# Two row groups turned together, the last class copy in two pieces, fewer waits on TensorE, and a third ScalarE column in two of the ten-chunk tables of a DLRM tower

## The chip, the cores and the metric

The kernel runs on one core of one Trainium2 chip. The metric is the device time of one execution in microseconds, the median of several runs. Engines are named as the profile names them: PE is TensorE (PEld its weight loads), DVE is VectorE, ACT is ScalarE, POOL is GpSimd, SP is SyncE, which issues the plain transfers.

## The reference

The kernel computes the interaction layer and the top network of a recommender, in fp32, for 512 samples:

```python
e = stack([tbl_n[ids[:, n]] for n in range(26)], axis=1)     # 512 x 26 x 128
combined = concatenate([dense[:, None, :], e], axis=1)       # 512 x 27 x 128
pairs = einsum('bfd,bgd->bfg', combined, combined)[:, iu0, iu1]   # 351 products per sample
h = concatenate([dense, pairs, dense], axis=1)               # 512 x 607
h = maximum(h @ W_top1 + b_top1, 0)                          # 512
h = maximum(h @ W_top2 + b_top2, 0)                          # 256
y = h @ W_top3                                               # 512 x 1
```

Ten of the tables are small (1000 or 1250 rows), the others have up to 125000 rows.

## The kernel before

The 512 samples are four tiles of 128. `feat` holds, for every sample, its 27 features as columns of 128 values; everything up to it is the lookup, everything after it the tower.

**The hot stage.** The ten small tables (`ONE_HOT`, numbered q = 0 to 9 in this order) are looked up by a matmul with a one-hot matrix, for all 512 samples at once. A table is padded to chunks of 128 rows: q = 0 to 4 have 8 chunks, q = 5 to 9 have 10. Each chunk is two matmuls with 512 columns, one with the high part of the table (`table_hi`, line 258), one with the rest (`table_lo`, line 259). ScalarE makes the high part of a whole table in one copy (`split_hi`, line 390). VectorE makes the low part chunk by chunk (`split_lo`, line 487) and, just behind each piece, that chunk's one-hot matrix (`make_hot`, line 497). The last chunks of a table, `ACT_CHUNKS[q]` of them, get their one-hot matrix from ScalarE in two steps (|id - row| on line 401, then 1 - that, cut at zero, on line 407), and their low part is one last piece on VectorE. `split_lo` of table q waits for `split_hi` of table q; `split_hi(q + 2)` stands in ScalarE's order behind the ScalarE columns of table q + 1:

```python
for q in range(NQ):
    make_hot(q + 1); split_hi(q + 2)      # where they exist
    if q % 2 == 1 or q == NQ - 1: keep_classes(q)
    keep_rows(FIRST_FILL[q])
```

One-hot matrices of VectorE have nine buffers, those of ScalarE four. After every second table ScalarE copies two tables' results from PSUM into `feat` (`keep_classes`, line 420).

**Gathered rows.** The other 16 features are gathered by GpSimd, one indirect transfer for each tile and feature, 64 in all, tile after tile. They come as rows and are turned by TensorE four features at a time (`turn_rows`, line 271), through two PSUM buffers that ScalarE empties into `feat` (`keep_rows`, line 429). A group is named (tile, group); there are 16. `FIRST_FILL`, `MID_FILL` and `FILL` say between which other work of TensorE each group is turned; ScalarE follows the same lists. (3, 3) is the last.

**The tower.** For each tile t TensorE makes all pair products, a small product for each sample (`gram_products`, line 285, two halves of 64 samples, two passes each, so 128 passes a half). VectorE transposes them out of PSUM and packs the 351 used ones (`pack`, lines 507 and 517). TensorE turns the packed pairs (`turn_pairs`, line 296), VectorE copies them (`keep_pairs`, line 524), then follow layer 1 (line 311 for the dense part, 320 for the pairs), layer 2 (333) and layer 3 (340). The order on TensorE is written out by hand: layer 1 and 2 of tile t - 1 stand between the halves of the pair products of tile t, then `FILL[t][0]`, `turn_pairs(t)`, layer 3 of t - 1, `FILL[t][1]`; `FILL[t - 1][2]` stands just before the pair products of tile t. Tile 0 has no earlier tile to fill with: after its products stand group (2, 0), two dense parts of layer 1, and `turn_pairs(0)`. In the first stretch of the kernel TensorE turns the identity 24 times (`warm_up`, line 347).

`w1x`, the sum of the two weight blocks that see `dense`, is made by VectorE once, before table 9 (line 556); it is first read by `layer1_dense(0, 0)`.

Of the kernel before, what the change touches and what calls it, by code (L numbers as in the profile page):

```python
# [4 lines left out]
BATCH, DIM = 512, 128  # L5
TABLES = 26
FEATURES = TABLES + 1
P = 128
# [12 lines left out]
TABLE_RING, HI_RING, LO_RING = 4, 3, 2  # L21
HOT_RING, ACT_RING = 9, 4

ACT_CHUNKS = [1, 1, 2, 1, 2, 2, 2, 2, 2, 2]

ID_BATCHES = [(0, 1), (1, 4), (4, len(ONE_HOT))]

# [7 lines left out]


MID_FILL = [(1, 3)]
FILL = [([(2, 0)], [], []), ([(2, 1), (2, 2)], [(2, 3)], []), ([(3, 0), (3, 1)], [(3, 2)], [(3, 3)]), ([], [], [])]


WARM_UP = 24
GRAM_BLOCKS = [(0, 16), (16, 32)]


# [23 lines left out]
def dlrm_tower_kernel(nc, dense, ids, hot_ids, tables, w_dense, w_pairs, b1, w2, b2, w3, out):  # L68
    f32, i32, i16, f32r = mybir.dt.float32, mybir.dt.int32, mybir.dt.int16, mybir.dt.float32r
    ALU, ACT = mybir.AluOpType, mybir.ActivationFunctionType  # L70

    with ExitStack() as ctx:
# [12 lines left out]
        NQ = len(ONE_HOT)  # L85
# [73 lines left out]
        def pieces_before(q):  # L159
            return sum(len(pieces(n)) for n in range(q))  # L160

        def act_chunks_before(q):
            return sum(ACT_CHUNKS[:q])

        def dve_chunks(q):
            return chunks(q) - ACT_CHUNKS[q]

        def dve_chunks_before(q):
            return chunks_before(q) - act_chunks_before(q)
# [66 lines left out]
        def _(pe):  # L236
# [7 lines left out]
            def hot_products(q):  # L244
                if q >= 4 and q % 2 == 0:
                    pe.wait_ge(hot_feat_ready, 1 + (q - 2) // 2)
                for k in range(chunks(q)):
                    if k <= dve_chunks(q):
                        pe.wait_ge(lo_ready, pieces_before(q) + k + 1)
                    if k < dve_chunks(q):  # L250
                        at = dve_chunks_before(q) + k
                        pe.wait_ge(hot_ready, at + 1)
                        moving = hot[:, at % HOT_RING, :]
                    else:
                        at = act_chunks_before(q) + k - dve_chunks(q)
                        pe.wait_ge(act_hot_ready, at + 1)
                        moving = act_hot[:, at % ACT_RING, :]
                    nc.tensor.matmul(hot_ps[:, q % 4, :], table_hi[:, q % HI_RING, k, :], moving, start=k == 0, stop=False)  # L258
                    nc.tensor.matmul(hot_ps[:, q % 4, :], table_lo[:, q % LO_RING, k, :], moving,  # L259
                                     start=False, stop=k == chunks(q) - 1).then_inc(hot_used, 1)  # L260

            def turn_rows(groups):
                for t, g in groups:
                    n = t * NG + g
                    pe.wait_ge(gathered[t][g], 16 * len(GROUPS[g]))
                    if n == 0:
                        pe.wait_ge(hot_feat_ready, 1)
                    if n >= 2:
                        pe.wait_ge(feat_ready, n - 1)
                    for s, c in enumerate(GROUPS[g]):  # L270
                        last = nc.tensor.transpose(rows_ps[:, n % 2, s, :], rows[:, t, c - GATHER0, :], ident[:, :])  # L271
                    last.then_inc(rows_turned, 1)

            def gram_products(t, first, end):
                if first == 0:
                    pe.wait_ge(feat_ready, (t + 1) * NG)
                    if t == 0:
                        pe.wait_ge(hot_feat_ready, 1 + (NQ + 1) // 2)
                        pe.wait_ge(spare_zero, 1)
                    if t >= 1:  # L280
                        pe.wait_ge(gram_ready, t)
                for i in range(first, end):
                    for j in range(4):
                        b = t * P + 32 * j + i
                        last = nc.tensor.matmul(gram_ps[32 * j:32 * j + STAT, i, 0:MOVING],  # L285
                                                flat_feat[:, b * SLOTS:b * SLOTS + STAT], feat[:, b, 0:MOVING],
                                                start=True, stop=True)
                if end == P // 4:
                    last.then_inc(gram_done, 1)

            def turn_pairs(t):
                pe.wait_ge(packed, t + 1)
                if t >= 1:
                    pe.wait_ge(pairs_ready, t)
                for n in range(PAIR_TILES):
                    last = nc.tensor.transpose(turn_ps[0:PAIR_ROWS, n, :],  # L296
                                               pairs[:, n * PAIR_ROWS:(n + 1) * PAIR_ROWS], ident[:, :])
                last.then_inc(pairs_turned, 1)

            def layer1_dense(t, m):  # L300
                if t == 0 and m == 0:
                    pe.wait_ge(w1_in, 48)
                    pe.wait_ge(w1x_ready, 1)
                    pe.wait_ge(dense_t_ready, 1)
                if t >= 1 and m == 0:
                    pe.wait_ge(h2_odd, t)
                if t >= 1 and m == 1:
                    pe.wait_ge(h1_odd, 2 * t)
                if m >= 2:
                    pe.wait_ge(h1_odd if m % 2 else h1_even, 2 * t + 1)  # L310
                nc.tensor.matmul(h1_ps[m], w1x[:, m * P:(m + 1) * P], dense_t[:, t * P:(t + 1) * P],  # L311
                                 start=True, stop=False)
# [24 lines left out]
            def layer3(t):  # L337
# [3 lines left out]
                                            start=k == 0, stop=k == H2C - 1)  # L341
                last.then_inc(y_done, 1)

            def warm_up():
                pe.wait_ge(ident_ready, 1)
                for n in range(WARM_UP):
                    nc.tensor.transpose(out_ps[:, n % 4, :], ident[:, :], ident[:, :])

            warm_up()
            for q in range(NQ):  # L350
# [8 lines left out]
            turn_rows(FILL[0][0])  # L359
            layer1_dense(0, 0)  # L360
            layer1_dense(0, 1)
            turn_pairs(0)
            turn_rows(FILL[0][1])
            for t in range(1, TILES):
                layer1(t - 1, 0, with_dense=t > 1)
# [18 lines left out]
        def _(act):  # L384
# [31 lines left out]
            def keep_classes(q):  # L416

                act.wait_ge(hot_used, chunks_before(q + 1))
                first = q - q % 2
                nc.scalar.copy(feat[:, 0:BATCH, 1 + first:2 + q],  # L420
                               hot_ps[:, first % 4:q % 4 + 1, :].rearrange("d s b -> d b s")
                               ).then_inc(hot_feat_ready, 1)

            def keep_rows(groups):
                for t, g in groups:
# [55 lines left out]
        def _(dve):  # L481
# [8 lines left out]
            def make_hot(q, first, end):  # L490
                if first == 0:
                    dve.wait_ge(hot_ids_in[id_batch(q)], 16)
                for k in range(first, end):
                    n = dve_chunks_before(q) + k
                    if n >= HOT_RING:
                        dve.wait_ge(hot_used, used_dve[n - HOT_RING])
                    nc.vector.tensor_scalar(hot[:, n % HOT_RING, :], hot_ids_sb[:, q, :],  # L497
                                            row_no[:, counts.index(chunks(q)), k:k + 1], None, ALU.is_equal
                                            ).then_inc(hot_ready, 1)

            def pack(t):
                dve.wait_ge(gram_done, t + 1)

                for part, c0 in ((0, HALF), (FEATURES, 0)):
                    if part:
                        dve.wait_ge(half_ready, t + 1)
                    nc.vector.transpose(gram[:, :, part:part + STAT],  # L507
                                        gram_ps[:, :, c0:c0 + HALF].rearrange("p i c -> p c i")
                                        ).then_inc(gram_ready if part else half_ready, 1)
                dve.wait_ge(gram_ready, t + 1)  # L510
                if t >= 1:
                    dve.wait_ge(pairs_turned, t)
                at = 0
                for first, step, cols in RECTS:
                    g = gram[:, :, :]
                    src = bass.AP(g.tensor, g.offset + first, [list(g.ap[0]), [step, HALF], [1, cols]])
                    last = nc.vector.tensor_copy(  # L517
                        pairs[:, at:at + HALF * cols].rearrange("p (r k) -> p r k", r=HALF), src)
                    at += HALF * cols
                last.then_inc(packed, 1)  # L520
# [30 lines left out]
                if piece >= 1:  # L551
                    make_hot(0, piece + 2, min(piece + 3, dve_chunks(0)))
            for q in range(1, NQ):
                if q == NQ - 1:
                    dve.wait_ge(w1_in, 48)
                    nc.vector.tensor_tensor(w1x[:, :], w1d[:, 0, :], w1d[:, 1, :], ALU.add).then_inc(w1x_ready, 1)
                for piece in range(len(pieces(q))):
                    split_lo(q, piece)
                    make_hot(q, piece, min(piece + 1, dve_chunks(q)))
            pack(0)  # L560
            keep_pairs(0)
            for t in range(1, TILES):
# [46 lines left out]
```

## Time and profile before

| | |
|---|---|
| median of 3 runs | 112.88 us (111.85 to 113.15) |
| the profiled execution | 111.03 us |
| span in its trace | 109.2 us, so 1.83 us lie around it |
| TensorE busy | 99.6 us (91%), granted clock full in all slices |
| VectorE, ScalarE, GpSimd busy | 63.8, 58.5, 63.9 us |
| hot stage on TensorE | 7.12 to 56.62 us |

Start times and durations in the rows further down are us from the start of the span. TensorE's busy share is near its limit everywhere, but a busy TensorE may be one whose matmuls follow each other slowly, so the starts of the matmuls and the chain of waits are read beside it.

### The profile page before, as it was taken

Reading aid. Unit: us, or ns where it says so; the run is one execution under the profiler, and the core shown is the slowest. Engines: PE = TensorE matmul, PEld = TensorE weight load, DVE = VectorE, ACT = ScalarE, POOL = GpSimd, SP = SyncE. Lnnn points to the kernel's source line nnn. Section 1 sums busy time; section 2 is a strip of 40 time slices with the busy share of each in tenths; the row PEclk is TensorE's granted clock in tenths of the full one; section 3 lists DMA queues with packets and bytes.
Section 4 is the critical chain, followed back from the end, with each engine's and each line's share of the span. In section 5 each row is a group of like instructions: output and inputs, shape, how many; then the busy total and the mean of one; then the engine's idle time right before and its main releaser. Section 6 shows DMA issues by size and latency. Waiting matters only on the chain.

```text
span 109.2 us, 3599 instructions
## 1 busy us (share of the span) xinstructions
PE 99.6 (91%) x1516; PEld 78.8 (72%) x1516; DVE 63.8 (58%) x196; ACT 58.5 (54%) x85; POOL 63.9 (58%) x71
## 2 busy tenths in 40 slices
PE   4999999999999999999987658999999997987992
PEld 4976457755777887867556547989888986976990
DVE  4098999999999999999920072017111721054111
ACT  4076698999999999999323221104601183110220
POOL 2777777777777776877777767777777200000000
PEclk9999999999999999999999999999999999999999
DMA  1599999667564999222122222222211200000000
GB/s 29 189 369 360 392 382 317 160 227 241 152 235 137 364 310 261 63 54 51 48 60 65 50 54 48 62 68 51 54 54 48 54 0 0 6 6 6 0 0 1
DMA packets 6350, 13.73 MB, mean 126 GB/s; under 512 B 1886, under 2 KB 3038, under 8 KB 6334
## 3 DMA queue, kind: packets, MB, share of 16 engines
q1 hardware_dynamic: 4286, 9.30, 25.2%
q0 software_dynamic: 2048, 4.20, 14.5%
q8 instruction: 12, 0.20, 0.7%
q14 instruction: 4, 0.03, 0.1%
HBM read 13.49 MB, written 0.00 MB: 124 GB/s over the span
## 4 chain that ended last, share of the span: by engine, by line
PE 85%; DVE 4%; DMA 4%; issue 4%; ACT 1%; SPq 0%; DVEq 0%
PE work_ps L258 23%; PE work_ps L259 19%; PE gram_ps L285 11%; PE work_ps L320 10%; PE work_ps L333 7%; PE rows_ps L271 6%; DMA hot_ids_sb<-hot_ids 4%; PE work_ps L311 4%; PE work_ps L340 2%; PE work_ps L296 2%; DVE hot L497 1%; DVE gram L507 1%; ACT feat L429 1%; DVE pairs L517 1%; DVE pairs_t L524 1%
## 5 line engine op out<-in xcount | busy, mean ns | idle before, releaser
L230 POOL DMA_INDIRECT rows<-tbl,ids_sb x64 | 63.1, 986 | 20.6 <-issue 19.2
L497 DVE TENSOR_SCALAR hot<-hot_ids_sb,row_no 128x512 fp32r<-128x512 int16 x73 | 36.4, 501 | 2.9 <-DMA hot_ids_sb<-hot_ids 2.9
L258 PE MATMUL work_ps<-hot,table_hi 128*128 128x512 f32 x73 | 31.5, 431 | 0.3 <-DVE table_lo L487 0.3
L259 PE MATMUL work_ps<-hot,table_lo 128*128 128x512 f32 x73 | 28.8, 394 | 0.0
L487 DVE TENSOR_TENSOR table_lo<-table,table_hi 128x128 fp32r<-128x128 f32 (+1 forms) x83 | 23.2, 289 | 0.5 <-ACT table_hi L390 0.5
L258 PEld LDWEIGHTS work_ps<-hot,table_hi 128*128 128x128 f32 x73 | 13.7, 187 | 12.1 <-issue 9.0
L285 PE MATMUL gram_ps<-feat 128*32 128x26 f32 x1024 | 12.9, 194 | 3.1 <-issue 1.9
L429 ACT COPY feat<-rows_ps 128x512 f32<-128x512 f32 x16 | 11.1, 718 | 7.8 <-PE rows_ps L271 7.8
L390 ACT CAST table_hi<-table 128x1280 fp32r<-128x1280 f32 (+2 forms) x11 | 11.7, 1062 | 6.2 <-DMA table<-tbl 6.2
L529 DVE TENSOR_SCALAR h<-work_ps,b_sb 128x128 f32<-128x128 f32 x8 | 2.8, 351 | 20.7 <-PE work_ps L320 20.7
L285 PEld LDWEIGHTS gram_ps<-feat 128*32 128x32 f32 x1024 | 10.9, 109 | 5.5 <-issue 3.4
L259 PEld LDWEIGHTS work_ps<-hot,table_lo 128*128 128x128 f32 x73 | 13.8, 189 | 1.3
L320 PE MATMUL work_ps<-pairs_t,w1p 117*128 117x128 f32 x96 | 13.3, 276 | 0.7 <-DVE pairs_t L524 0.7
L320 PEld LDWEIGHTS work_ps<-pairs_t,w1p 117*128 117x128 f32 x96 | 11.9, 191 | 0.8 <-DVE pairs_t L524 0.8
L401 ACT ACTIVATE distance<-hot_ids_sb,minus_row_no 128x512 f32<-128x512 int16 x17 | 12.3, 723 | 0.2
L507 DVE STREAM_TRANSPOSE gram<-gram_ps 128x416 f32<-128x416 f32 x8 | 4.9, 617 | 12.6 <-PE gram_ps L285 12.5
L407 ACT ACTIVATE act_hot<-distance 128x512 fp32r<-128x512 f32 x17 | 10.8, 633 | 0.5
L436 ACT ACTIVATE h<-work_ps,b_sb 128x128 f32<-128x128 f32 x8 | 2.9, 367 | 14.5 <-PE work_ps L320 14.5
L420 ACT COPY feat<-work_ps 128x1024 f32<-128x1024 f32 x5 | 7.5, 1508 | 3.7 <-PE work_ps L259 3.7
L271 PE MATMUL rows_ps<-ident,rows 128*128 128x128 f32 x64 | 9.3, 275 | 0.1
L333 PE MATMUL work_ps<-h,w_sb 128*128 128x128 f32 x64 | 8.4, 282 | 1.0 <-issue 1.0
L333 PEld LDWEIGHTS work_ps<-h,w_sb 128*128 128x128 f32 x64 | 7.6, 191 | 1.3 <-issue 1.2
(35 smaller groups left out, 71.4 us busy)
## 6 DMA issues: line engine op xcount, KB each, us to landing
table<-tbl SPq DMA_DIRECT2D x5, 640.0 KB, 4.4
table<-tbl SPq DMA_DIRECT2D x4, 512.0 KB, 8.6
rows<-tbl,ids_sb POOLq DMA_INDIRECT x64, 3.8
hot_ids_sb<-hot_ids SPq DMA_DIRECT2D x1, 768.0 KB, 10.4
w1p<-w_pairs SPq DMA_DIRECT2D x1, 702.0 KB
table<-tbl SPq DMA_DIRECT2D x2, 256.0 KB, 4.6
w1d<-w_dense SPq DMA_DIRECT2D x1, 512.0 KB
w_sb<-w SPq DMA_DIRECT2D x1, 512.0 KB, 8.7
```

What stands on the lines that cost most here:

```text
L230: nc.gpsimd.indirect_dma_start(rows[:, t, c - GATHER0, :], None, tables[f - 1], bass.IndirectOffsetOnAxis(ap=ids_sb[:, t, f - 1:f], axis=0 ...
L258: nc.tensor.matmul(hot_ps[:, q % 4, :], table_hi[:, q % HI_RING, k, :], moving, start=k == 0, stop=False)
L259: nc.tensor.matmul(hot_ps[:, q % 4, :], table_lo[:, q % LO_RING, k, :], moving, start=False, stop=k == chunks(q) - 1).then_inc(hot_used, 1)
L271: last = nc.tensor.transpose(rows_ps[:, n % 2, s, :], rows[:, t, c - GATHER0, :], ident[:, :])
L285: last = nc.tensor.matmul(gram_ps[32 * j:32 * j + STAT, i, 0:MOVING], flat_feat[:, b * SLOTS:b * SLOTS + STAT], feat[:, b, 0:MOVING], star ...
L320: last = nc.tensor.matmul(h1_ps[m], w1p[:, n, m * P:(m + 1) * P], pairs_t[:, n, :], start=False, stop=n == PAIR_TILES - 1)
L333: last = nc.tensor.matmul(h2_ps[m], w2_sb[:, k, m * P:(m + 1) * P], h1[:, k, :], start=k == 0, stop=k == H1C - 1)
L390: nc.scalar.copy(table_hi[:, q % HI_RING, first:end, :], table[:, q % TABLE_RING, first:end, :]).then_inc(hi_ready, 1)
L401: nc.scalar.activation(distance[:, :], hot_ids_sb[:, q, :], ACT.Abs, bias=minus_row_no[:, counts.index(chunks(q)), k:k + 1]).then_inc(dist ...
L429: nc.scalar.copy(feat[:, t * P:(t + 1) * P, c0:c0 + k], rows_ps[:, n % 2, 0:k, :].rearrange("d s b -> d b s")).then_inc(feat_ready, 1)
L487: nc.vector.tensor_tensor(table_lo[:, q % LO_RING, first:end, :], table[:, q % TABLE_RING, first:end, :], table_hi[:, q % HI_RING, first:e ...
L497: nc.vector.tensor_scalar(hot[:, n % HOT_RING, :], hot_ids_sb[:, q, :], row_no[:, counts.index(chunks(q)), k:k + 1], None, ALU.is_equal).t ...
```

## The change

Six edits:

- `ACT_CHUNKS` of q = 6 and q = 8 go from 2 to 3: one chunk of each passes from VectorE to ScalarE.
- `w1x` is made after all of VectorE's hot work and not before table 9.
- For q of 1 and more, TensorE waits for `lo_ready` only at the first ScalarE chunk of a table; on VectorE's chunks the wait for the one-hot matrix is left, which is made behind the low part.
- The last `keep_classes` copies tile 0's samples first and the other three tiles in a second instruction; two waits of TensorE on that second copy are added (before layer 1 of tile 0, before the pair products of tile 1).
- The identity is turned 28 times at the start, not 24, 10 times before `turn_pairs(0)` and 7 times after it.
- Group (3, 3) moves from its place just before the pair products of tile 3 to just behind (3, 2), before layer 1 of tile 2.

```diff
-ACT_CHUNKS = [1, 1, 2, 1, 2, 2, 2, 2, 2, 2]
+ACT_CHUNKS = [1, 1, 2, 1, 2, 2, 3, 2, 3, 2]
...
-FILL = [([(2, 0)], [], []), ([(2, 1), (2, 2)], [(2, 3)], []), ([(3, 0), (3, 1)], [(3, 2)], [(3, 3)]), ([], [], [])]
-WARM_UP = 24
+FILL = [([(2, 0)], [], []), ([(2, 1), (2, 2)], [(2, 3)], []), ([(3, 0), (3, 1)], [(3, 2), (3, 3)], []), ([], [], [])]
+WARM_UP, WARM_PACK, WARM_PAIRS = 28, 10, 7
...
                 for k in range(chunks(q)):
-                    if k <= dve_chunks(q):
-                        pe.wait_ge(lo_ready, pieces_before(q) + k + 1)
                     if k < dve_chunks(q):
+                        if q == 0:
+                            pe.wait_ge(lo_ready, k + 1)
                         at = dve_chunks_before(q) + k
                         pe.wait_ge(hot_ready, at + 1)
                         moving = hot[:, at % HOT_RING, :]
                     else:
+                        if k == dve_chunks(q):
+                            pe.wait_ge(lo_ready, pieces_before(q) + k + 1)
...
                     if t >= 1:
                         pe.wait_ge(gram_ready, t)
+                    if t == 1:
+                        pe.wait_ge(hot_feat_ready, 2 + (NQ + 1) // 2)
...
                 if t == 0 and m == 0:
+                    pe.wait_ge(hot_feat_ready, 2 + (NQ + 1) // 2)
                     pe.wait_ge(w1_in, 48)
...
+            def keep_warm(count):
+                for n in range(count):
+                    nc.tensor.transpose(out_ps[:, n % 4, :], ident[:, :], ident[:, :])
...
             layer1_dense(0, 0)
             layer1_dense(0, 1)
+            keep_warm(WARM_PACK)
             turn_pairs(0)
+            keep_warm(WARM_PAIRS)
             turn_rows(FILL[0][1])
...
-                nc.scalar.copy(feat[:, 0:BATCH, 1 + first:2 + q],
-                               hot_ps[:, first % 4:q % 4 + 1, :].rearrange("d s b -> d b s")
-                               ).then_inc(hot_feat_ready, 1)
+                for b0, b1 in [(0, P), (P, BATCH)] if q == NQ - 1 else [(0, BATCH)]:
+                    nc.scalar.copy(feat[:, b0:b1, 1 + first:2 + q],
+                                   hot_ps[:, first % 4:q % 4 + 1, b0:b1].rearrange("d s b -> d b s")
+                                   ).then_inc(hot_feat_ready, 1)
...
             for q in range(1, NQ):
-                if q == NQ - 1:
-                    dve.wait_ge(w1_in, 48)
-                    nc.vector.tensor_tensor(w1x[:, :], w1d[:, 0, :], w1d[:, 1, :], ALU.add).then_inc(w1x_ready, 1)
                 for piece in range(len(pieces(q))):
                     split_lo(q, piece)
                     make_hot(q, piece, min(piece + 1, dve_chunks(q)))
+            dve.wait_ge(w1_in, 48)
+            nc.vector.tensor_tensor(w1x[:, :], w1d[:, 0, :], w1d[:, 1, :], ALU.add).then_inc(w1x_ready, 1)
             pack(0)
```

## Rows read from the trace of the kernel before

**Rows 1.** The page, the chain that ended last, shares by engine.
```profile
PE 85%; DVE 4%; DMA 4%; issue 4%; ACT 1%; SPq 0%; DVEq 0%
```
**Rows 2.** The same chain in order of time, around 56 us: start, duration, what.
```profile
55.47 0.23 PE work_ps L259
...
56.62 0.44 PE rows_ps L271 x4
57.06 0.79 issue
```
**Rows 3.** VectorE's timeline, tables 7 to 9: start, duration, line, operation, tiles.
```profile
43.57 0.61 DVE L487 TENSOR_TENSOR table_lo<-table,table_hi 128x256 fp32r<-128x256 f32 x2
...
49.22 0.68 DVE L556 TENSOR_TENSOR w1x<-w1d 128x512 f32<-128x512 f32 x1
49.82 0.28 DVE L487 TENSOR_TENSOR table_lo<-table,table_hi 128x128 fp32r<-128x128 f32 x1
...
54.77 0.41 DVE L487 TENSOR_TENSOR table_lo<-table,table_hi 128x256 fp32r<-128x256 f32 x1
```
**Rows 4.** ScalarE's timeline; in brackets the idle time before, where there was any.
```profile
32.66 0.71 ACT L401 ACTIVATE distance<-hot_ids_sb,minus_row_no 128x512 f32<-128x512 int16 x1
...
34.08 0.72 ACT L401 ACTIVATE distance<-hot_ids_sb,minus_row_no 128x512 f32<-128x512 int16 x1
...
41.48 1.25 ACT L390 CAST table_hi<-table 128x1280 fp32r<-128x1280 f32 x1
...
45.93 1.26 ACT L390 CAST table_hi<-table 128x1280 fp32r<-128x1280 f32 x1
...
56.66 1.09 ACT L420 COPY feat<-work_ps 128x1024 f32<-128x1024 f32 x1 [3.72 <-PE work_ps L259]
```
**Rows 5.** Timeline of TensorE's weight loads around its two long unexplained gaps.
```profile
58.70 0.61 PEld L285 LDWEIGHTS gram_ps<-feat 128*32 128x32 f32 x57 [0.16 <-issue]
...
60.06 0.90 PEld L285 LDWEIGHTS gram_ps<-feat 128*32 128x32 f32 x66 [0.17 <-issue]
...
62.05 0.63 PEld L285 LDWEIGHTS gram_ps<-feat 128*32 128x32 f32 x62 [1.09 <-issue]
...
95.64 1.10 PEld L285 LDWEIGHTS gram_ps<-feat 128*32 128x32 f32 x119 [0.16 <-issue]
...
96.78 0.97 PEld L333 LDWEIGHTS work_ps<-h,w_sb 128*128 128x128 f32 x8
...
98.92 0.97 PEld L333 LDWEIGHTS work_ps<-h,w_sb 128*128 128x128 f32 x8 [1.18 <-issue]
```
**Rows 6.** The page's DMA queues: packets, MB, share of 16 engines.
```profile
q8 instruction: 12, 0.20, 0.7%
```
**Rows 7.** TensorE's matmuls from layer 1 of tile 2 to the products of tile 3.
```profile
88.94 0.39 PE L311 MATMUL work_ps<-dense_t,w1x 128*128 128x128 f32 x2
...
90.72 0.60 PE L271 MATMUL rows_ps<-ident,rows 128*128 128x128 f32 x4
92.12 1.29 PE L285 MATMUL gram_ps<-feat 128*32 128x26 f32 x128 [0.79 <-ACT feat L429]
```
**Rows 8.** GpSimd's timeline, its last gather.
```profile
84.29 0.94 POOL L230 DMA_INDIRECT rows<-tbl,ids_sb  x1 [0.30 <-issue]
```
**Rows 9.** Stretches: width, each engine's busy time, clock, DMA share, GB/s.
```profile
86.00:86.50 0.50, 0.50 (x7) 0.50 (x6) 0.47 (x2) 0.29 (x1) 0.00 (x0) 1.00 0.37 90
86.50:87.00 0.50, 0.50 (x7) 0.50 (x6) 0.50 (x3) 0.00 (x0) 0.00 (x0) 1.00 0.00 0
```
**Rows 10.** The tile `rows`: all gathers, from issue to landing.
```profile
DMA to landing us min/median/max: 2.5/3.8/7.1
```
**Rows 11.** TensorE's matmuls around `turn_pairs(0)`.
```profile
64.77 0.59 PE L296 MATMUL work_ps<-ident,pairs 128*117 128x128 f32 x3 [0.95 <-DVE pairs L517]
66.00 1.60 PE L320 MATMUL work_ps<-pairs_t,w1p 117*128 117x128 f32 x12 [0.65 <-DVE pairs_t L524]
```
**Rows 12.** TensorE's first work, the turns of the identity.
```profile
1.54 5.32 PE L347 MATMUL work_ps<-ident 128*128 128x128 f32 x24 [1.54 <-POOL ident L223]
```

More of the change, by code:

```diff
@@ L342, in layer3 @@
                 last.then_inc(y_done, 1)
+            def keep_warm(count):
+                for n in range(count):
+                    nc.tensor.transpose(out_ps[:, n % 4, :], ident[:, :], ident[:, :])
             def warm_up():
                 pe.wait_ge(ident_ready, 1)
-                for n in range(WARM_UP):
-                    nc.tensor.transpose(out_ps[:, n % 4, :], ident[:, :], ident[:, :])
+                keep_warm(WARM_UP)
             warm_up()
```

## The prediction, made before the changed kernel was run

> **What bounds the kernel now.** I read the chain of waits first: 85% of it is TensorE's own work [rows 1]. That doesn't make TensorE the bound everywhere, so I followed the chain in time [rows 2] and laid the other engines' timelines beside it. Four places matter.
>
> *The hot stage, to 56.62.* TensorE needs 0.23 us for a matmul that waits for nothing [rows 2], 0.46 for a chunk and 4.6 for a ten-chunk table. VectorE needs more: from the first low piece of table 9 (49.82) to its last (54.77) it makes eight chunks in 4.95 us, 0.62 each [rows 3]. In the last table TensorE follows VectorE chunk by chunk; from VectorE's last piece to the end of the table it takes another 1.85 (54.77 to 56.62). Just before that table `w1x` costs VectorE 0.60 (49.22 to 49.82). The reader should also see ScalarE: from the row at 32.66 on, no row of its timeline carries a bracket, up to the one at 56.66, with 3.72 us [rows 4]. So it ran out of work only at 52.94. ScalarE works on a queue that is late against its order, and what is put into that queue moves all behind it.
>
> *The step from the hot stage to the pair products.* TensorE ends its last turned group at 57.06 and then stands 0.79 to 57.85 [rows 2]. The trace calls it issue, but ScalarE's class copy runs 56.66 to 57.75 [rows 4], and the products wait for it.
>
> *Two gaps of about 1 us without a releaser*, at 61 and 98 [rows 5]. Counting loads gives them a common measure. From the small gap before 58.70 to the gap before 62.05 there are 57 + 4 + 66 = 127 loads (the 4 are a turned group); from the small gap before 95.64 to the one before 98.92 there are 119 + 8 = 127. A period that counts instructions and not work is a block of code. The page has a queue of 12 instruction packets with 0.20 MB in all [rows 6], some 16 KB each. In both places TensorE crossed two block ends 3.28 (95.64 to 98.92) and 3.35 us (58.70 to 62.05) apart; elsewhere 127 loads take longer and the gaps are small. I read it as: the next block takes about 3.3 us to come, and a stretch that uses a block faster stands for the rest.
>
> *Before the products of tile 3* TensorE turns (3, 3) at 90.72 and then stands 0.79 for ScalarE's copy of it [rows 7].
>
> **The change, part by part.** The sum is against the profiled execution: 109.2 span, 1.83 around it, 111.03. The median of the runs is 112.88, 1.85 more; I take the differences over as they are.
>
> *Third ScalarE column (q = 6, 8).* It takes a chunk of 0.62 from VectorE in each table and makes its last piece longer, by up to half of the 0.41 of a two-chunk piece [rows 3]: 0.42 to 0.62 saved each. ScalarE pays 1.42 each (32.66 to 34.08, one column) [rows 4]. Queued behind it there is the high part of the table after next. The copy for table 8, at 41.48, goes to 42.90 and ends at 44.15, where VectorE wanted it in the pair of pieces at 43.57 [rows 3, 4], and earlier still with its saving: what was saved in table 6 is waited away. The copy for table 9 goes by 2.84, from 45.93 to 48.77, and ends at 50.03. VectorE started that table at 49.82 although `w1x` stood ahead of it. So VectorE starts table 9 0.2 us later than now, and the 4.95 and the 1.85 follow: end of the hot stage 56.85, **+0.2**. Bounds: +0.5, if VectorE resumes late in both tables; -1.3, if ScalarE gets these copies out in time (first rival). I take +0.2, since the ScalarE rows have no idle time to give. The ScalarE columns themselves come in time: all that stands ahead of the last class copy, those of table 9 too, ends at 52.94 + 2.84 = 55.8, and TensorE reads the last of them at about 56.4.
>
> *`w1x` later.* 0.60 off VectorE's path, but a wait for ScalarE takes its place; it is contained in the +0.2. It is then made at about 55, and TensorE reads it near 63: nothing.
>
> *Fewer waits.* A satisfied wait shows no cost (0.23 with and without one). Where TensorE follows VectorE it could start up to 0.1 us sooner, once for the stage, or lose as much; I take 0. But 66 waits are gone from the code, which shifts the blocks of code (below).
>
> *Class copy in two pieces.* The 1024 elements take 1.09; the first 256 cost between 0.27 (their share) and 0.71 (what 512 elements take on line 401) [rows 4], and I take 0.45, nearer to the share because both are PSUM copies of one form. That makes 1.09 - 0.45 = **-0.64**, bounds -0.38 and -0.82; the turned group ends 0.44 after the table, so it doesn't bind. The second piece ends near 58.3 and TensorE's added waits on it stand near 63 and 67: nothing; without that cover each us of lateness would count. (1, 2) is copied behind it, also long before (2, 0) needs its buffer near 62.
>
> *Identity turns.* Four more at the start are 4 x 0.21 (5.32 / 24, rounded) [rows 12], so TensorE is free near 7.5 and not before 7.12; the start moves 0.4, and the stage is fed by VectorE there, so it is caught up. Ten before `turn_pairs(0)`: a turn is 0.11 (0.44 for four [rows 2]), so 1.1 in an idle time of 0.95; seven after it: 0.77 in 0.65 [rows 11]. They overshoot by 0.15 and 0.12. Against that, a start from idle is slow: twelve matmuls of layer 1 take 1.60 there. I take **0**, bounds -0.2 and +0.3.
>
> *(3, 3) earlier.* The 0.79 before tile 3's products go, since the copy runs beside layer 1; the turn itself only moves: **-0.79**. What is late next: its gather. GpSimd issues the last one at 84.29 [rows 8], and in the half us from 86.5 no transfer moves any byte [rows 9], so it has landed near 86.8, at the shortest landing time of 2.5 [rows 10]. TensorE will want it where layer 1 starts now, 88.94 [rows 7], less the 0.44 gained before: 88.5. Cover 1.7 us. Queued behind that wait is layer 1 of tile 2. On ScalarE the copy comes ahead of layer 1's first output, which ends after it anyway.
>
> *Blocks of code.* Where a matmul had two waits, the second must be an instruction, where it has one it can ride along; no row shows a wait, so this is a choice. By it 66 instructions go (one for each of VectorE's chunks in tables 1 to 9), 2 come with the added waits, and 21 more turns bring 42 loads and matmuls: 22 fewer, so the last crossing falls 11 loads later, from the 9th of 16 layer-2 loads to the third load of `turn_pairs(3)`. The block then holds 108 loads of the products (1.0 us), sixteen of layer 2 (2 x 0.97) and two turns, 3.2 us against 3.3 to come: the gap shrinks from 1.18 to about 0.1, **-1.0**, with layer 3 and layer 1 behind it. The packed pairs, which come about 2.0 after the products, are just there. The gap at 61 stays: both crossings move 29 loads and remain 127 loads of products apart. If no wait is an instruction of its own the crossing moves the other way, into the products, and the gap stays: 0. So the ends are -1.18 and 0.
>
> *Sum:* +0.2 - 0.64 + 0 - 0.79 - 1.0 = -2.2. Span 107.0, the profiled execution 108.8, the median **110.6**.
>
> **The rivals.**
>
> *ScalarE is in time* (0.13). If its columns or copies run faster, VectorE ends 0.60 + 2 x 0.42 to 0.62 earlier, TensorE's own 4.6 per table limits the gain to about 1.3: -1.5 against the forecast, 109.1. For it: VectorE is the late engine in the last table. Against it: a ScalarE timeline without idle time.
>
> *The gap at 98 stays* (0.20): 111.6. For it: the position rests on a count of waits that the trace doesn't show. Against: 127 twice. The Trainium skill ("Runtime: NRT & Kernel Launch", instruction fetch mechanics) speaks for this rival: it has the crossing of a 16 KiB block of code as mostly hidden, and by that rule the gap would be something else and stay. The trace doesn't agree that blocks are hidden, if my count is right: 1.09 and 1.18 us between loads [rows 5].
>
> *The start from idle was the loss* (0.08). The runs of before lie up to 2.1 us above the profiled execution; if that is a slower TensorE after the idle times around tile 0's pack, which the profiled run doesn't show (its granted clock is full), the turns give up to 1 us more: 109.6.
>
> *The change doesn't do what it says* (0.06): the turns cost their 0.3, the gap comes back at another crossing and ScalarE costs 0.5: with -0.64 and -0.79 that is -0.6, 112.3, and a little more if the copy's first piece is dear.
>
> *Slower: the last gather lands late* (0.06). One transfer holds layer 1 of tile 2 behind it. From 88.5 each us counts in full; from about 90.8 the kernel is slower than before. At the longest landing time seen, 7.1, it lands at 91.4: 2.9 over the forecast, 113.5, and over 114 if GpSimd's pace slips by another half us.
>
> **How the numbers follow.** The forecast has 0.47, with a range of its own of 109.9 to 111.3. A median here can be told from no change at about 1%, so faster is below 111.75, slower above 114.0. Faster: the forecast, the first and the third rival (0.68) and a good third of the gap's 0.20, 0.75 in all. Same: the rest of it, the change that does nothing and half of the late gather, 0.19. Slower 0.06. The range 109.0 to 112.4 leaves out the late gather and the fringes, about 0.15.
>
> **What would show it.** ScalarE's copy for table 9 ends near 50.0 and VectorE's first low piece of that table starts on it. TensorE's products start near 57.4. No idle time ahead of the products of tile 3. Layer 2 of tile 2 in one stretch, a small gap at `turn_pairs(3)`; the gap at 61 as long as now. I am wrong if VectorE starts table 9 before 49, if (3, 3) waits for its gather, or if a 1 us gap stands at another place of the tower.

## The result, and the profile after

The changed kernel takes 108.69 us (median of 4, 108.57 to 109.46) beside 112.52 us of the kernel before: ratio 0.9675, 95% interval 0.9609 to 0.9741. That is 3.8 us, where 2.2 were forecast, and below the range. The profiled executions differ by less: 109.46 against 111.03 us, so 1.6 (1.5 in their spans, 107.7 against 109.2). Of the other 2.2 us of the medians, 1.5 lie on the side of the kernel before (112.52 against its profiled 111.03) and 0.8 on that of the changed one (109.46 against 108.69).

The chain that ended last, shares by engine, after (before: [rows 1]):

```profile
PE 85%; DMA 6%; issue 3%; SPq 2%; ACT 1%; DVE 1%
```

VectorE is nearly off the chain. ScalarE's timeline after (before: [rows 4]): the high parts of tables 8 and 9, and the class copy in two pieces.

```profile
42.83 1.25 ACT L402 CAST table_hi<-table 128x1280 fp32r<-128x1280 f32 x1
...
48.70 1.25 ACT L402 CAST table_hi<-table 128x1280 fp32r<-128x1280 f32 x1
...
56.89 1.17 ACT L434 COPY feat<-work_ps 128x256 f32<-128x256 f32 x2 [1.18 <-PE work_ps L263]
```

VectorE's timeline after (before: [rows 3]): its first low pieces of tables 8 and 9, each with the wait ahead of it, and its last piece.

```profile
44.11 0.29 DVE L501 TENSOR_TENSOR table_lo<-table,table_hi 128x128 fp32r<-128x128 f32 x1 [0.77 <-ACT table_hi L402]
...
49.98 0.29 DVE L501 TENSOR_TENSOR table_lo<-table,table_hi 128x128 fp32r<-128x128 f32 x1 [0.99 <-ACT table_hi L402]
...
55.05 0.41 DVE L501 TENSOR_TENSOR table_lo<-table,table_hi 128x256 fp32r<-128x256 f32 x1
```

What VectorE saves, it waits for ScalarE: 0.77 and 0.99 us, with 49.95 as the end of the cast and 49.98 as the start of the piece. From the last piece to the turned group behind the table it is again 1.81 (55.05 to 56.86).

TensorE's matmuls after, from the products of tile 0 to the pairs of tile 3 (before: [rows 7, 11]):

```profile
57.38 1.78 PE L291 MATMUL gram_ps<-feat 128*32 128x26 f32 x128
...
59.75 1.53 PE L291 MATMUL gram_ps<-feat 128*32 128x26 f32 x93
62.56 0.50 PE L291 MATMUL gram_ps<-feat 128*32 128x26 f32 x35 [1.28 <-issue]
...
65.08 0.59 PE L302 MATMUL work_ps<-ident,pairs 128*117 128x128 f32 x3
...
91.36 1.29 PE L291 MATMUL gram_ps<-feat 128*32 128x26 f32 x128
...
95.83 2.05 PE L340 MATMUL work_ps<-h,w_sb 128*128 128x128 f32 x16
97.88 0.37 PE L302 MATMUL work_ps<-ident,pairs 128*117 128x128 f32 x1
98.47 0.38 PE L302 MATMUL work_ps<-ident,pairs 128*117 128x128 f32 x2 [0.22 <-issue]
```

The reader should see four things. The products start at 57.38. The unexplained gap inside them has moved from the 65th to the 93rd of 128, and is longer. There is no idle time ahead of the products of tile 3 (91.36), nor ahead of the turns of tile 0's pairs (65.08), where the identity turns now stand. Layer 2 of tile 2 is one stretch of sixteen, and the short gap stands among the turns of the pairs.

The kernel before shows a mean granted TensorE clock of 0.97 to 0.985 over its span in some executions and 1.00 in the others; since this is part of the cause, executions at full clock (1.00) are also compared by themselves below.

### The profile page after: what moved, and what is told of

The parts are those of the page before. It is cut to its first block, busy times and chain, and to the rows that moved or that the text cites. A ratio compares the mean times of both kernels' runs of the same rounds, so it can differ in the third digit from the quotient of the medians.

```text
span 107.7 us, 3582 instructions
## 1 busy us (share of the span) xinstructions
PE 101.2 (94%) x1537; PEld 80.8 (75%) x1537; DVE 63.0 (59%) x192; ACT 61.2 (57%) x90; POOL 65.0 (60%) x71
## 4 chain that ended last, share of the span: by engine, by line
PE 85%; DMA 6%; issue 3%; SPq 2%; ACT 1%; DVE 1%
PE work_ps L262 22%; PE work_ps L263 18%; PE gram_ps L291 12%; PE work_ps L327 10%; PE work_ps L340 7%; PE rows_ps L275 7%; DMA table<-tbl 6%; PE work_ps L318 4%; PE work_ps L347 2%; PE work_ps L302 2%; PE work_ps L353 2%; ACT table_hi L402 1%; SPq L194 1%; SPq L183 1%; PE rows_ps L242 0%
## 5 line engine op out<-in xcount | busy, mean ns | idle before, releaser
L231 POOL DMA_INDIRECT rows<-tbl,ids_sb x64 | 64.2, 1004 | 20.6 <-issue 19.2
L511 DVE TENSOR_SCALAR hot<-hot_ids_sb,row_no 128x512 fp32r<-128x512 int16 x71 | 35.3, 499 | 2.3 <-DMA hot_ids_sb<-hot_ids 2.3
L263 PE MATMUL work_ps<-hot,table_lo 128*128 128x512 f32 x71 | 28.0, 395 | 0.0
L501 DVE TENSOR_TENSOR table_lo<-table,table_hi 128x128 fp32r<-128x128 f32 (+2 forms) x81 | 23.1, 294 | 2.9 <-ACT table_hi L402 2.8
L413 ACT ACTIVATE distance<-hot_ids_sb,minus_row_no 128x512 f32<-128x512 int16 x19 | 13.8, 727 | 0.3
L419 ACT ACTIVATE act_hot<-distance 128x512 fp32r<-128x512 f32 x19 | 12.0, 633 | 0.6
L353 PE MATMUL work_ps<-ident 128*128 128x128 f32 x45 | 7.6, 342 | 1.5 <-POOL ident L224 1.5
L275 PEld LDWEIGHTS rows_ps<-ident,rows 128*128 128x128 f32 x64 | 7.4, 141 | 1.4 <-issue 0.6
L434 ACT COPY feat<-work_ps 128x1024 f32<-128x1024 f32 (+2 forms) x6 | 7.7, 1294 | 1.2 <-PE work_ps L263 1.2
```

Source lines behind the costliest of these rows:

```text
L231: nc.gpsimd.indirect_dma_start(rows[:, t, c - GATHER0, :], None, tables[f - 1], bass.IndirectOffsetOnAxis(ap=ids_sb[:, t, f - 1:f], axis=0 ...
L413: nc.scalar.activation(distance[:, :], hot_ids_sb[:, q, :], ACT.Abs, bias=minus_row_no[:, counts.index(chunks(q)), k:k + 1]).then_inc(dist ...
L419: nc.scalar.activation(act_hot[:, n % ACT_RING, :], distance[:, :], ACT.Relu, bias=1.0, scale=-1.0).then_inc(act_hot_ready, 1)
L501: nc.vector.tensor_tensor(table_lo[:, q % LO_RING, first:end, :], table[:, q % TABLE_RING, first:end, :], table_hi[:, q % HI_RING, first:e ...
```

## The experiments

Each ran beside its own executions of the kernel before on the same chip: 29 with the first four kernels, 11 with the next four, 23 with the last four. Ratios and their 95% intervals are to these.

**The kernel before, again.** No edit.

> The kernel before, unchanged, to see each of its executions: spans and granted clocks. In the profiles the change is worth 1.6 us (111.03 to 109.46), in the medians 3.8 (112.52 to 108.69), so the timed executions of the kernel before must hold about 2 us that its first profile does not show. Idle-clock theory: some executions show spans near 111 us with a granted clock below 1.00 (0.97 to 0.99), the place being the idle times around the pack of tile 0 (64 to 66 us). Code-block theory: clock 1.00 throughout, and the gaps at 61 and 98 us longer than 1.0 us in another profile (1.5 to 2). Third possibility: the first profile was simply the fast end of a wide spread, and a new one shows nothing different.

Median 112.19 of 12; ratio to itself 1.0049 (1.0009 to 1.0089), so 0.5% tells nothing here. The profile shows the two unexplained gaps again (code gaps from here on), 0.46 us at 61 and 1.53 at 98, at the same loads as before but of other lengths. The clocks are part of the answer: 5 of these 12 executions show less than 0.99. Over the 63 executions of the kernel before that stand beside the experiments it is 23, with a median of 112.5 against 111.4 of the 40 at full clock. So the first profile couldn't show where this is lost: its execution was one at full clock.

**The turns alone**, on the kernel before.

```diff
...
+            keep_warm(10)
             turn_pairs(0)
+            keep_warm(7)
```

> The kernel before with the 10 and 7 identity turns around turn_pairs(0) alone. Idle-clock theory: 1.5 to 2 us faster than before, all executions at clock 1.00. Code-block theory: 34 more instructions put the last crossing 17 loads earlier, into the second half of tile 3's products, where the gap of 1 us stays, so no gain: ratio 0.997 to 1.003. The recorded forecast: between -0.2 and +0.3 us.

12 of 12 executions at clock 1.00. Median 111.04 beside 111.48, ratio 0.9969 (0.9936 to 1.0002): the gain is smaller than expected, since only about a third of the executions beside it had the loss, and not clear of none. The last code gap stands behind 119 products, where the count had put it, but it is 0.44 and not 1 us long:

```profile
96.66 1.20 PE L285 MATMUL gram_ps<-feat 128*32 128x26 f32 x119
98.30 0.27 PE L285 MATMUL gram_ps<-feat 128*32 128x26 f32 x9 [0.44 <-issue]
```

**The changed kernel without these turns.**

```diff
-WARM_UP, WARM_PACK, WARM_PAIRS = 28, 10, 7
+WARM_UP, WARM_PACK, WARM_PAIRS = 28, 0, 0
```

> The changed kernel with both sets of turns around turn_pairs(0) left out, 28 at the start kept. Idle-clock theory: 1.5 to 2 us slower than the changed kernel (110.2 to 110.7), with executions at a clock below 1.00. Code-block theory: 34 fewer instructions move the last crossing 17 loads later, behind the turns of tile 3's pairs; the rest of the gap there (0.22) goes too, and the time is 0.1 to 0.4 lower than the changed kernel (108.3 to 108.6).

Three of six executions at 0.97 to 0.984; they take 110.18, 111.53 and 113.03. The ratio is 0.9869 (0.9825 to 0.9912). The profile caught one of them (its stretches: width, busy time and count of PE, PEld, DVE, ACT and POOL, then the clock, DMA share, GB/s):

```profile
64.00:65.00 1.00, 0.66 (x3) 0.48 (x3) 0.29 (x2) 0.00 (x0) 0.69 (x2) 0.80 0.11 29
65.00:66.00 1.00, 0.35 (x2) 0.22 (x2) 0.56 (x1) 0.00 (x0) 0.69 (x2) 0.50 0.22 66
...
69.00:70.00 1.00, 1.00 (x91) 1.00 (x84) 0.10 (x1) 0.00 (x0) 0.69 (x2) 0.50 0.05 12
70.00:72.00 2.00, 2.00 (x53) 1.88 (x46) 0.00 (x0) 0.00 (x0) 1.57 (x2) 0.65 0.29 74
```

TensorE's two waits around the turns of tile 0's pairs, the first for VectorE's pack and the second for its copy of the turned pairs:

```profile
64.34 0.79 PE L302 MATMUL work_ps<-ident,pairs 128*117 128x128 f32 x3 [1.20 <-DVE pairs L531]
65.78 2.93 PE L327 MATMUL work_ps<-pairs_t,w1p 117*128 117x128 f32 x12 [0.65 <-DVE pairs_t L538]
```

Between them the granted clock falls to 0.50 (1.2 of 2.4 GHz), and it stays low while TensorE is fully busy again, to about 71.4 (an estimate, from the 0.65 of the last stretch). The three executions at full clock have a median of 109.86, beside 109.84 and 108.93 for the changed kernel in the two later comparisons: no sign that the turns cost anything at full clock, as far as three executions can tell. The 0.1 to 0.4 expected from the moved code block is not to be seen in three executions.

**Fewer waits alone**, on the kernel before.

```diff
-                    if k <= dve_chunks(q):
-                        pe.wait_ge(lo_ready, pieces_before(q) + k + 1)
                     if k < dve_chunks(q):
+                        if q == 0:
+                            pe.wait_ge(lo_ready, k + 1)
...
+                        if k == dve_chunks(q):
+                            pe.wait_ge(lo_ready, pieces_before(q) + k + 1)
```

> The kernel before with the fewer lo_ready waits alone. Code-block theory: 66 fewer instructions move the last crossing 33 loads later, out of layer 2 of tile 2 into layer 1 of tile 3, behind slow work; the 1 us gap at 98 is gone and the median falls by 1.0 to 1.2 us (ratio 0.990); the gap at 61 stays within 0.3 us of its length. If the gap at 98 has another cause: nothing changes (ratio 0.998 to 1.002). If waits themselves cost TensorE something, the hot stage ends earlier than 56.6.

```profile
59.56 1.26 PE L287 MATMUL gram_ps<-feat 128*32 128x26 f32 x97
61.84 0.45 PE L287 MATMUL gram_ps<-feat 128*32 128x26 f32 x31 [1.02 <-issue]
...
96.76 2.05 PE L335 MATMUL work_ps<-h,w_sb 128*128 128x128 f32 x16
```

With nothing done but 66 waits taken out, the gap in layer 2 is gone and the other has moved by 32 matmuls (65 to 97), as the removed instructions say (66 / 2 = 33). The time over all is 0.9965 (0.9924 to 1.0006), not clear of no gain, with seven of twelve executions at a lower clock; the five at full clock have 110.35 beside 111.31 of the kernel before at full clock: -0.96. The hot stage ends at 56.25, 0.37 earlier, but nothing shows that waits cost TensorE time: the turns of `dense` near 16 us already start 0.35 earlier here (15.95 against 16.30), and in a kernel with all its waits (`w1x` later alone) at 16.05.

What the gap waits for can be read from the transfers on the instruction queue. In the kernel before, one packet of it falls into 96.7 to 97.8:

```profile
q8 instruction: 1, 0.02, 5.3%
```

It runs from 96.75 to 97.69, and TensorE's loads, idle from 97.75, go on at 98.92, 1.24 after it has landed. Behind the hot stage the 14 profiles of this case have 24 code gaps of more than 0.4 us between loads, and every one of them ends 1.19 to 1.54 us after such a packet has landed. The packet starts 0.07 to 1.54 us after the load that stands 128 loads ahead and takes 0.93 to 1.40. So the reading as blocks of code is borne out, and so is a gap whose length changes from one execution to the next.

**The changed kernel, again.** No edit.

> The changed kernel unchanged, beside many executions of the kernel before. If the forecast's sum (-2.2) plus the clock that the turns keep (about 0.5 in the median) is the whole story: 2.5 to 2.9 us below the kernel before, ratio 0.974 to 0.978, and all executions at clock 1.00. If there is a further gain that no profile shows: ratio 0.965 as in the first comparison.

Ratio 0.9803 (0.9743 to 0.9863), a smaller gain than either expectation: 109.84 is 1.8 below the median of all executions beside it (111.66), less than the 2.5 to 2.9 that sum and clock would give, and the 3.8 of the first comparison doesn't come back. All six are at clock 1.00, 1.7 below the 111.56 of the kernel before at full clock, against the forecast's 2.2. The gap in tile 0's products is 1.22.

**Two ScalarE columns everywhere**, on the changed kernel.

```diff
-ACT_CHUNKS = [1, 1, 2, 1, 2, 2, 3, 2, 3, 2]
+ACT_CHUNKS = [1, 1, 2, 1, 2, 2, 2, 2, 2, 2]
```

> The changed kernel with two ScalarE columns in all ten-chunk tables, as before. Late-ScalarE theory (the third column makes the high part of tables 8 and 9 late): VectorE starts table 9 at about 49.2 instead of 49.98, the hot stage ends near 56.0 instead of 56.9, and the time falls by 0.6 to 0.9 us against the changed kernel. If the third column relieves VectorE as it is meant to: slower by 0.5 to 1.0 us.

Ratio 0.9691 (0.9631 to 0.9751), median 108.68, 1.16 below the changed kernel beside it. The hot stage ends at 55.86 (57.11 in the changed kernel's profile beside it) and VectorE doesn't wait for ScalarE in tables 4 to 9. In the changed kernel the third columns cost about a microsecond.

**(3, 3) back at its old place**, on the changed kernel.

```diff
-([(3, 0), (3, 1)], [(3, 2), (3, 3)], [])
+([(3, 0), (3, 1)], [(3, 2)], [(3, 3)])
```

> The changed kernel with group (3, 3) back at its old place. The idle 0.79 us ahead of tile 3's products returns: slower than the changed kernel by 0.7 to 0.9 us. If the gather or a code block takes over what the move gave: less than 0.3.

110.60 (0.9884, 0.9831 to 0.9937): 0.76 above the changed kernel, with the old 0.79 of idle time in the profile. The size is the expected one, though the two intervals overlap.

**The class copy in one piece**, on the changed kernel, and without the two waits on the second.

```diff
-                    if t == 1:
-                        pe.wait_ge(hot_feat_ready, 2 + (NQ + 1) // 2)
...
-                    pe.wait_ge(hot_feat_ready, 2 + (NQ + 1) // 2)
...
-                for b0, b1 in [(0, P), (P, BATCH)] if q == NQ - 1 else [(0, BATCH)]:
+                for b0, b1 in [(0, BATCH)]:
```

> The changed kernel with the last class copy in one piece, and without the two waits on the second piece. The products of tile 0 start 0.5 to 0.64 us later (57.9 to 58.0), and the time is 0.4 to 0.65 higher than the changed kernel's. If the code block that ends inside tile 0's products sets their end, the start is worth less: 0 to 0.3.

From the copy's start to the products' start it is 1.18 (57.16 to 58.34) beside 0.49 in the changed kernel's profile beside it (57.14 to 57.63): the 0.69 is there. The time is not: 109.48 (0.9764, 0.9697 to 0.9830), no slower than the changed kernel. In this profile the code gap behind it is 0.68 and not 1.22. The packet that ends the gap lands at 61.11 here and at 61.42 in the changed kernel's profile beside it, and the loads go on 1.35 and 1.30 later: in both the block of code, and not the start of the products, sets the end of tile 0's products. Whether an earlier start also brings the block earlier isn't settled: in eight profiles with the gap at this place it is 0.34, 0.68, 0.71, 0.77, 1.05, 1.16, 1.22 and 1.28 us, with no order by the products' start.

**The third columns alone**, on the kernel before; the same `ACT_CHUNKS` as in the change.

```diff
-ACT_CHUNKS = [1, 1, 2, 1, 2, 2, 2, 2, 2, 2]
+ACT_CHUNKS = [1, 1, 2, 1, 2, 2, 3, 2, 3, 2]
```

> The kernel before with the third columns in tables 6 and 8 alone. Late-ScalarE theory: VectorE waits about 0.7 for the high part of table 8; that of table 9 ends 2.84 later than now, near 50.0, and table 9's first low piece starts on it; the hot stage ends at 56.7 to 57.0, 0.1 to 0.4 later than before, so the time is the same or up to 0.4 higher. If the columns relieve VectorE: 0.5 to 0.9 us faster.

1.0022 (0.9985 to 1.0059): nothing gained, although VectorE has two chunks less. `w1x` and the first low piece of table 9, with the wait ahead of it:

```profile
49.48 0.68 DVE L556 TENSOR_TENSOR w1x<-w1d 128x512 f32<-128x512 f32 x1
50.61 0.29 DVE L487 TENSOR_TENSOR table_lo<-table,table_hi 128x128 fp32r<-128x128 f32 x1 [0.46 <-ACT table_hi L390]
```

The stage ends at 57.46 and not at 56.7 to 57.0. All of it is later here than forecast, by the arrival of table 3: ScalarE starts its high part at 17.39 and that of table 9 at 49.33, 31.94 later. In the six other profiles of kernels with both columns it is 31.9 to 32.0 as well (16.76 and 48.70 in the changed kernel's first). ScalarE's timeline shows no idle time between the two, and it starts on table 3 when its transfer lands: with both third columns, that arrival sets the end of the stage.

**`w1x` later alone**, on the kernel before.

```diff
-                if q == NQ - 1:
-                    dve.wait_ge(w1_in, 48)
-                    nc.vector.tensor_tensor(w1x[:, :], w1d[:, 0, :], w1d[:, 1, :], ALU.add).then_inc(w1x_ready, 1)
...
+            dve.wait_ge(w1_in, 48)
+            nc.vector.tensor_tensor(w1x[:, :], w1d[:, 0, :], w1d[:, 1, :], ALU.add).then_inc(w1x_ready, 1)
             pack(0)
```

> The kernel before with w1x moved behind VectorE's hot work alone. VectorE follows in the last table: the stage ends 0.5 to 0.6 earlier, near 56.0, and the time falls by 0.4 to 0.6 (ratio 0.995). If TensorE's own pace takes over: 0 to 0.3.

0.9953 (0.9896 to 1.0010); the seven executions at full clock 110.87 beside 111.25. The hot stage ends at 55.81. So a gain of about the expected size (0.38 at full clock) where VectorE is followed, and by itself not clear of noise.

**The order of the high parts**, on the changed kernel: a third column in table 6 only, and from there on the high part ahead of the ScalarE columns.

```diff
-ACT_CHUNKS = [1, 1, 2, 1, 2, 2, 3, 2, 3, 2]
+ACT_CHUNKS = [1, 1, 2, 1, 2, 2, 3, 2, 2, 2]
...
+                if q + 2 < NQ and q >= 4:
+                    split_hi(q + 2)
                 if q + 1 < NQ:
                     make_hot(q + 1)
-                if q + 2 < NQ:
+                if q + 2 < NQ and q < 4:
                     split_hi(q + 2)
```

> The changed kernel with the third ScalarE column in table 6 only, and from table 4 on ScalarE makes the high part of table q + 2 before its columns of table q + 1. Late-ScalarE theory: VectorE never waits for a high part after table 3, saves 0.45 in table 6 and the 0.60 of w1x, and the hot stage ends near 55.6; 1.2 to 1.4 us below the changed kernel, 0.3 to 0.5 below the version with two columns everywhere. If the order of the high parts is not the cause: as the changed kernel, within 0.4 us.

Median 107.67, 0.9649 (0.9597 to 0.9701), below both kernels: 1.6 below the changed kernel beside it (109.28), 4.0 below the kernel before. Two things differ here, the order and table 8's column, and no run separates them. VectorE doesn't wait for a high part in tables 4 to 9, and the hot stage ends near 55.2. And here the late gather, the forecast's rival for the slower side, shows itself, at TensorE's turn of (3, 3):

```profile
87.46 0.66 PE L275 MATMUL rows_ps<-ident,rows 128*128 128x128 f32 x4 [0.27 <-DMA rows<-tbl,ids_sb]
```

The chain that ended last now runs through the last gather (issued at 84.95, 2.46 to landing) and, ahead of it, through GpSimd's gathers one behind the other. By this chain, what is taken off the front of the kernel from here on is no longer worth its length.

**The changed kernel a third time.** No edit.

> The changed kernel once more, beside a further set of executions of the kernel before, since its first comparison (0.9675) and its second (0.980) differ. If the size of the change is the forecast's 2.2 us: ratio 0.978 to 0.983. If the first comparison was the typical one: 0.965 to 0.970. In its profile, the copy of table 9's high part starts 31.9 to 32.0 us after that of table 3, as in the five profiles of kernels with both third columns so far.

0.9762 (0.9688 to 0.9837), between the two expectations and nearer to the forecast's size. The five of six executions at full clock have 108.93 beside 111.25: -2.3; over all executions it is 109.28 beside 111.67, -2.4. The code gap is 0.34 in its profile, and 31.91 lie between the two high parts (16.99 and 48.90), as expected.

## Why the prediction was wrong, point by point

**Where it failed: "I take the differences over as they are", and the 0 for the turns.** The sum of -2.2 was put on a median of 112.88, as if the 1.85 us between it and the profiled execution belonged to every execution and the change left them alone. The 63 later executions of the kernel before have a median of 111.56, 1.3 lower. On that base the same sum gives 109.4, and the two later comparisons measured 109.84 and 109.28, both inside the range. One cause of the difference is found: 23 of the 63 run with a lower clock and are 1.2 us longer. Among the kernels with both sets of turns this is one of 53 executions, the first five of the changed kernel included; among those without, beside the 63, it is 25 of 54. So the turns, put at nothing, remove a loss that the profile of before couldn't show. It stood as the third rival, with 0.08; its mechanism is shown by the clock row above, in one profile, but its size is less than the up to 1 us given there: over all 63 executions it is worth 0.2 in the median (111.56 against 111.36) and about 0.4 in the mean (an estimate, 23 of 63 times 1.2).

**What stays open of the first 3.8.** It didn't come back: over all executions the later comparisons give -1.8 and -2.4. The first four executions of the kernel before have a median of 112.52, like that of the later ones at lower clock; their clocks weren't recorded, so how many of them it were isn't known. The first five of the changed kernel were all at full clock (108.57 to 108.82 but for the profiled one), so the turns can't be why they are faster than most of the later ones (108.35 to 110.28 at full clock), and no run says why. Two spreads of that size are shown, the code gap in tile 0 (0.34 to 1.28) and the arrival of table 3 (its high part begins at 16.72 to 17.39 in the profiles with both third columns).

**The size at full clock.** The two later comparisons give -1.7 and -2.3 us, where the forecast has -2.2. The differences of the single edits at full clock (`w1x` -0.38, third columns +0.29, waits -0.96, turns -0.27, (3, 3) -0.76, copy +0.36) add up to -1.7, though each is uncertain by some tenths and the edits act on one another.

**Term by term, in the profiled executions.**

- *Hot stage, +0.2:* right in mechanism. It ends at 56.86 (forecast 56.85), on the wait that was named. That it fits to 0.01 is luck: with table 3's arrival it lies between 56.69 and 57.46 in seven profiles. The two-column experiment, where the waits for the high part are gone and the stage ends a microsecond earlier, supports the late high part as the cause, and so does the order experiment, which keeps one third column and has no such wait.
- *Class copy, -0.64 with the products at 57.4:* the start is right, 57.38. In the time it isn't seen (one-piece experiment): the block of code behind it sets when tile 0's products end.
- *Gap at 61, 0:* right in place (forecast 29 matmuls later, measured 28). In this profile it is 1.28 against 1.00, and in others of the same kernel 1.22 and 0.34: one profile can't give its size. The interval between two blocks isn't the 3.3 us that I took from two rows: from the 128th load ahead to the end of the gap it is 2.74 to 3.88 in the 24 gaps. Tile 0's products end at 63.06 here, 0.25 later than before.
- *(3, 3), -0.79:* right, 0.76 by experiment. The gather was in time, though with less cover than the 1.7 that was worked out: GpSimd issues the last one at 85.34 here and not at 84.29, no byte moves from 88.0 to 90, and the two groups start at 88.55.
- *Code block at 98, -1.0:* mechanism and place right, to the load of the third turn of the pairs (the 19th behind the products, 10 loads on; 11, as counted, would be the one behind it). The size is off: from the last product to the end of the turns it was 3.56 and is 2.94, so -0.6. The block came about 3.7 us after the one before (an estimate: the 19th product of the half that starts at 94.56, at about 94.8, to 98.47), not 3.3, and 0.22 of idle time is left.
- *Turns, 0:* right at full clock, where tile 0's pairs and layer 1 start 0.05 after VectorE's results (65.08 on 65.03, 66.32 on 66.27), as before; see above for the rest. The four at the start didn't delay the first table: the pitch of the early turns isn't 0.21 throughout, nine of them take 1.34 near 6 us, and the first table's matmuls start at 6.75, where they started at 7.12 before.

**The rivals.** ScalarE in time: no. The gap at 98 stays: no. Taking out waits moved a 1 us gap by the counted number of matmuls in one place and removed it in the other, and each long gap ends 1.2 to 1.5 us behind a packet of the instruction queue. The Trainium skill ("Runtime: NRT & Kernel Launch", instruction fetch mechanics) has the crossing of a block as mostly hidden; the measurements of this stretch don't agree, with up to 1.53 us of idle TensorE. No change and the late gather: no, though the gather appears some 1.5 us of gain further on, in the order experiment.

## What to carry to other kernels

Before a forecast is put on a median, see whether the profiled execution is one of its kind: three executions gave a median 1.3 us above that of 63. Part of such a difference can be a term with a cause, here a TensorE clock that falls in a double wait in a third of the executions, and then the change may act on it. Where an engine's timeline shows no idle time, don't ask whether it has room for one more step, but what stands behind that step in its order. And where TensorE issues hundreds of small matmuls in a row, count instructions between unexplained gaps: if the count repeats, instructions taken out ahead move the gap, as 66 of them did here.

## What the runs showed of the hardware that wasn't expected

The wait at the end of a code block varies from execution to execution at the same instruction: 0.34, 1.22 and 1.28 us in three profiles of the changed kernel, 0.99 and 1.53 in two of the kernel before. So a single profile can't rank two versions that differ by half a microsecond. In all 24 such waits of over 0.4 us TensorE goes on 1.19 to 1.54 us after the packet of the instruction queue has landed. In the profile without the turns the granted clock fell to 0.50 between the two waits around the turns of the pairs, near 64.6 (an estimate, from the 0.80 of that microsecond), and stayed there for more than 6 us although TensorE was fully busy from 66. Seventeen identity turns of about 0.11 us in these waits (1.15 for ten, 0.81 for seven) kept the clock full in 52 of 53 executions, with the matmuls behind each wait still starting 0.05 us after what they waited for, in the changed kernel's profile. Whether the ten or the seven matter isn't shown.
